# Probability-by-value products of two batches issued alternately, with one joint wait before the second half

**Profile.** The page is one execution under the profiler, slowest core; times in us unless marked ns, Lnnn a source line. Parts: engine busy times, 40 slices in busy tenths (PEclk is TensorE's granted clock), DMA queues, the critical chain, the costliest instruction groups (busy, mean ns, idle before and its releaser), DMA issues.

```text
span 1991.4 us, 35578 instructions
## 1 busy us (share of the span) xinstructions
PE 1830.7 (92%) x12177; PEld 1599.0 (80%) x12177; DVE 1452.3 (73%) x3066; ACT 915.3 (46%) x1853; POOL 742.0 (37%) x575
## 2 busy tenths in 40 slices
PE   6899999999999966989999999998899897999998
PEld 6788888888888765877788877877787786888887
DVE  4367776777676767777877777787777786878876
ACT  4333434343334354654555555455555543444443
POOL 0011101110111045544554544455554442666565
PEclk8899999999999987998889999899999997999999
DMA  4000110101010310000000000000000013111100
GB/s 158 1 25 27 36 31 27 31 29 34 24 37 16 133 32 1 9 9 17 17 8 16 16 16 8 16 16 8 16 16 16 9 45 103 33 33 33 63 12 22
DMA packets 60249, 59.50 MB, mean 30 GB/s; under 512 B 4152, under 2 KB 58768, under 8 KB 59664
## 3 DMA queue, kind: packets, MB, share of 16 engines
q1 hardware_dynamic: 60176, 58.55, 9.4%
HBM read 41.75 MB, written 16.78 MB: 29 GB/s over the span
## 4 chain that ended last, share of the span: by engine, by line
PE 66%; DVE 20%; issue 6%; ACT 6%; POOL 1%; DMA 1%; DVEq 0%; ACTq 0%; SPq 0%; POOLq 0%
PE b_proj L423 22%; PE b_score L423 16%; PE b_out L423 16%; PE b_pv L423 8%; DVE mask_rot L1360 4%; PE b_pv L636 2%; ACT qT L839 2%; DVE qT L1358 2%; DVE U L1177 2%; ACT mask_rot L839 2%; DVE rs_y L239 1%; ACT prob L950 1%; DVE rs_t L236 1%; DVE rs_t L237 1%; PE b_misc L501 1%
## 5 line engine op out<-in xcount | busy, mean ns | idle before, releaser
L423 PE MATMUL b_proj<-hT,weights 128*128 128x256 f32 x3456 | 437.1, 286 | 8.0 <-ACT qT L839 6.4
L423 PEld LDWEIGHTS b_proj<-hT,weights 128*128 128x128 f32 x3456 | 424.0, 193 | 11.8 <-ACT qT L839 7.0
L423 PE MATMUL b_out<-weights,U 128*128 128x512 f32 (+1 forms) x2048 | 397.9, 348 | 3.3 <-DVE summed L1326 3.3
L423 PEld LDWEIGHTS b_out<-weights,U 128*128 128x128 f32 x2048 | 315.7, 190 | 78.3 <-issue 16.3
L1607 POOL TENSOR_TENSOR prob<-prob,sm 128x512 f32<-128x512 f32 x128 | 139.1, 1108 | 512.7 <-DVE sm L1296 415.1
L423 PE MATMUL b_score<-k_blocks,qT 128*128 128x128 f32 x2048 | 277.1, 291 | 0.0
L423 PEld LDWEIGHTS b_score<-k_blocks,qT 128*128 128x128 f32 x2048 | 251.7, 200 | 31.1 <-issue 31.1
L1177 DVE TENSOR_TENSOR U<-b_pv,U 128x512 fp32r<-128x512 f32 x256 | 164.7, 685 | 99.3 <-ACT U L839 98.0
L1632 POOL TENSOR_TENSOR qT<-qT,mask_rot 64x512 f32<-64x512 f32 x128 | 180.8, 1412 | 129.4 <-DVE mask_rot L1360 128.1
L839 ACT ACTIVATE U<-b_pv 128x512 fp32r<-128x512 f32 x256 | 139.5, 596 | 141.1 <-PE b_pv L423 140.3
L839 ACT ACTIVATE mask_rot<-qT 32x512 f32<-32x512 f32 x224 | 140.8, 629 | 58.6 <-DVE mask_rot L1360 55.4
(11 more groups left out here) (156 smaller groups left out, 2771.4 us busy)
## 6 DMA issues: line engine op xcount, KB each, us to landing
xin<-in_x_dram SPq DMA_DIRECT2D x16, 256.0 KB, 2.8
res<-in_x_dram SPq DMA_DIRECT2D x16, 256.0 KB, 2.8
x_scratch<-summed SPq DMA_DIRECT2D x32, 128.0 KB, 1.8
y_scratch<-ln_out SPq DMA_DIRECT2D x32, 128.0 KB, 1.9
xin<-y_scratch SPq DMA_DIRECT2D x16, 256.0 KB, 2.7
res<-y_scratch SPq DMA_DIRECT2D x16, 256.0 KB, 2.8
y_scratch<-summed SPq DMA_DIRECT2D x32, 128.0 KB, 1.8
k_blocks<-y_scratch SPq DMA_DIRECT2D x8, 512.0 KB, 4.8
```

What stands on the lines that cost most here:

```text
L423: return nc.tensor.matmul(dst, lhsT, rhs, start=start, stop=stop, skip_group_check=True)
```

**Starting point.**

| | before |
|---|---|
| time, median of 3 runs | 1992.91 us (1992.52 to 1994.37) |
| span of the profiled execution | 1991.4 us |
| TensorE matmul (PE) busy | 1830.7 us, 92% |
| TensorE weight load (PEld) busy | 1599.0 us, 80% |
| VectorE (DVE) busy | 1452.3 us, 73% |
| ScalarE (ACT) busy | 915.3 us, 46% |
| GpSimd (POOL) busy | 742.0 us, 37% |
| `b_pv<-PT,V` matmuls | 1152, 153.5 us busy, mean 338 ns |
| window 60 to 560 us (cross-attention) | PE busy 489.31 of 500 us, clock 0.99 |
| window 640 to 1660 us (self-attention) | PE busy 912.09 of 1020 us, clock 0.92 |

**Task.**

```python
# cross-attention: 16 heads on 8 key/value heads of 128
attn = softmax(q k^T / sqrt(128));  out = einsum('bhts,bhsd->bhtd', attn, v);  x = x + out @ Wo
# self-attention: 16 heads on 4 key/value heads of 128, causal
attn = softmax(scores);             o = einsum('bhqk,bhkd->bhqd', attn, v);    x1 = res + o @ wo
# then, per token, 2 of 8 experts:  x1 + moe(rmsnorm(x1))
```

**Change tried.** Before, the three matmuls (or, in the self-attention, the twice three) of batch 0 are issued, then those of batch 1. After, the two batches take turns: for each column block and each of the three parts, the matmul of batch 0 and then that of batch 1. The matmuls, their operands and their banks are the same. In the second half TensorE no longer waits for `U` of batch 0 ahead of batch 0 and for `U` of batch 1 ahead of batch 1, but once for both ahead of the first. Each batch still signals on its own last matmul.

```diff
-                for b in range(2):
-                    if half == 1:
-                        pe.wait_ge(s["u_hi"], 4 * n + b + 1)
-                        pe.wait_ge(s["u_lo"], 4 * n + b + 1)
-                    rows = slice(b * S, (b + 1) * S)
-                    if ph == CROSS:
-                        last = mm3(b_pv[b][:], lambda l: V[rows, t, l, 0:DV],
-                                   lambda l: PT[rows, l, half * 512:(half + 1) * 512], first=True, final=True)
-                    else:
-                        for a in range(2):
-                            c, kv = half * 512 + a * 256, half * 2 + a
-                            last = mm3(b_pv[b][:, a * 256:(a + 1) * 256],
-                                       lambda l: V[rows, t, l, kv * HD:(kv + 1) * HD],
-                                       lambda l: PT[rows, l, c:c + 256], first=True, final=True)
-                    last.then_inc(s["pv_ps"], 1)
+                if half == 1:
+                    pe.wait_ge(s["u_hi"], 4 * n + 2)
+                    pe.wait_ge(s["u_lo"], 4 * n + 2)
+                width = 512 if ph == CROSS else 256
+                for a in range(512 // width):
+                    c = half * 512 + a * width
+                    d = slice(0, DV) if ph == CROSS else slice((half * 2 + a) * HD, (half * 2 + a + 1) * HD)
+                    for i, (lv, lp) in enumerate(((0, 0), (0, 1), (1, 0))):
+                        for b in range(2):
+                            rows = slice(b * S, (b + 1) * S)
+                            last = mm(b_pv[b][:, a * width:(a + 1) * width], V[rows, t, lv, d],
+                                      PT[rows, lp, c:c + width], start=i == 0, stop=i == 2)
+                            if i == 2 and a == 512 // width - 1:
+                                last.then_inc(s["pv_ps"], 1)
```

**Outcome.** About level: a run takes 0.14% more time than it did.

The kernel with the change takes 1996.87 us (median of 20 runs, 1991.38 to 1999.51); the kernel before 1993.62 us (20 runs). The ratio is 1.0014, 95% interval 1.0008 to 1.0021. So the change is worth nothing, at most a few us of loss.

The account below looks back on a forecast made before the run. TensorE was taken to bound the kernel around the change. Cross-attention 5 us plus 7 kept of the self-attention's 19 gave 12 us of gain: 1981 us, 8 times in 10 between 1968 and 1991.

Parts of the forecast that it names:

- The bound: Around the change TensorE sets the pace: busy 489.31 of 500 us in the cross-attention window, 912.09 of 1020 in the self-attention.
- The cross-attention's 5 us: Cross-attention: products of half 0 fall from 0.90 to about 0.75 us, gaining 0.15 us on 32 tiles; half 1 nothing.
- The self-attention's products: Self-attention: alternating batches overlap in pairs, 1.26 us falling towards 0.75; half 0 gains up to 0.5 us, 16 us in all.
- The small term for half 1: Self-attention, half 1: about 0.1 us gained, 3 us in all, since the output projection behind it waits for the sum.
- the 19 us: Self-attention: 16 us from half 0 plus 3 from half 1; the larger part lost to longer ScalarE and VectorE waits, 7 kept.
- The way to the other side: Batch 0's last product later, so copies into `U`, joint wait and next transposes later: 0.1 us on 64 tiles, giving 1999 us.

**Why the prediction was wrong.**

**The bound.** The prediction forecast 12 us of gain because TensorE bounds the kernel around the change. In the cross-attention its busy share, 489 of 500 us, still says so; no run tested it. In the self-attention the step failed: there VectorE's chain of work sets when a tile can go on. Shown by relieving VectorE: with three quarters of its rotation products left out and TensorE's matmuls the same, the program fell from 1995.24 to 1870.37 us, and an even tile, which had held 4.5 us of TensorE waits in 31.50 us, took 22.97 us with none. In that kernel the new order shortened 25 tiles of the self-attention by 5.0 us; with VectorE's work whole it lengthened them by 1.1, and when measured again shortened them by 0.1. A busy share of 89% was read as a bound, though the waits for ScalarE and VectorE in every group of two tiles were seen. It is a mean of an odd tile in which TensorE was busy throughout (26.58 of 26.58 us) and an even one with long waits (27.01 of 31.50). Even in the odd tile nothing was gained, since VectorE's `U` came 4.37 us after the first product in either order and half 1 had to wait for it. Freed TensorE time therefore turned into TensorE waits: those for `q_factor`, `U` and the sum grew by 41.0 us, that for `qT` fell by 8.7, together from 87.0 to 119.3 us. About 7 us of this growth is waiting that the products' records held before. This is the main cause of the missing gain.

**The cross-attention's 5 us.** They came from charging 0.29 ns a column against an estimate of 0.245 for perfect overlap. The group took 0.90 us before and 0.89 after: the old order had nothing left to give there. TensorE already ran batch 1's products beside batch 0's: the six started in three pairs, the two of a pair 0.01 us apart or less, although the program issues batch 0's three first. This step of the sum was wrong outright.

**The self-attention's products.** The mechanism was right, and only the size was a little high: neighbours on different halves of the partitions overlap, and a group went from 1.25 to 0.91 us, 0.34 gained where up to 0.5 was estimated. The Trainium skill, "TensorE: Matmul & The Clock Gate", Part 3, says that matmuls with a short contraction placed in distinct row groups run concurrently. The trace agrees in the self-attention (12 products of 256 columns in 0.91 us), and shows that in the cross-attention the grouped order gets the same overlap. The small term for half 1 was right in kind: with VectorE relieved half 1 gained 0.02 to 0.06 us, since the projection behind it waits for the sum.

**What was kept of the 19 us.** The prediction expected later waits to take most of the self-attention's 19 us and kept 7, a share that no row gave. Nothing was left, for three reasons that the traces show. The consumer waits for batch 0's last product alone, and alternation does not bring that forward: in an even tile it starts 0.70 us after the first product and ScalarE's copy 1.01 us after it in both orders. From there VectorE's work to the next tile's transposes takes 6.50 us in both, and it had only 0.19 us to spare. And in the even tile TensorE ran the V projection at its 1.2 GHz level for longer (granted clock 0.53 instead of 0.58 in one such tile), 5.23 instead of 4.89 us on average (5.08 when the change was measured again).

**The way to the other side.** The prediction feared 0.1 us on 64 tiles through later copies and the joint wait. The copies were not later. The joint wait does hold TensorE (20.4 us of waits for `U`), but with one wait for each batch the hold only moves in between the batches (8.8 us of waits, and 11.8 us more in the products' records), and put into the old order alone the joint wait measured 0.9998 (0.9981 to 1.0015), no cost.

**What stays open.** The change measured 1.0014 once and 1.0003 the second time; the alternation with a wait for each batch 0.9984, and the alternation in the self-attention alone 0.9986, these two on another chip than the second measurement. The tiles of the traces do not account for these differences of up to 6 us. The profiled executions differ most in the stretches between and after the attentions, by 3 to 5 us, where TensorE's clock fell or rose at other times. Whether a kernel lands there by its own timing or by chance was not settled. Nor was it tried how much of the even tile the clock costs by itself.

**What to carry to other kernels.**

Before pricing time saved on a busy engine, follow one period of the loop and ask which engine's work ends last ahead of the next period; a share of 89% beside regular waits is not yet a bound, and it can be the mean of a stage with no slack and one with much. When reordering independent matmuls, look at which of their results is consumed first: if it does not come earlier, the consumer's chain does not move. Compute the rate of the group before in each stage separately, since one stage may already have the overlap that the reordering is to give. And a fall of busy time, or of one wait, is not a gain by itself: a wait can move in and out of the records of a group.

**What the hardware did that was not expected.**

Small VectorE operations stretch when GpSimd runs. In the kernel after, ahead of `q_factor`, the reciprocal-root steps on 128x8 elements:

```profile
1145.30 2.67 POOL L1624 TENSOR_TENSOR mask_rot<-qT,sin_all 32x512 f32<-32x512 f32 x2 [1.53 <-ACT qT L838]
1145.44 1.18 DVE L236 TENSOR_TENSOR rs_t<-rs_y 128x8 f32<-128x8 f32 x1
...
1146.65 0.17 DVE L237 SCALAR_TENSOR_TENSOR rs_t<-rs_t,rs_v 128x8 f32<-128x8 f32 x1
1146.85 1.14 DVE L239 SCALAR_TENSOR_TENSOR rs_y<-rs_t,rs_y 128x8 f32<-128x8 f32 x1
...
1151.54 0.16 DVE L1262 TENSOR_SCALAR q_factor<-rs_y 128x4 f32<-128x4 f32 x1
```

Such a step takes 0.17 us alone and 1.14 to 1.18 us when it has to wait for a product of GpSimd of 1.3 us to end: the first GpSimd product ended at 1146.59 us, the step that started beside it at 1146.62. The Trainium skill, "SBUF — State Buffer", section "Who interferes with whom", says that a VectorE instruction with two SBUF inputs contends with a GpSimd instruction that reads SBUF, that the ports they share are an exclusive lock, and that issue order decides which of the two is blocked. The trace agrees with its 0.17 and 1.18 us: GpSimd's product had started first, at 1145.30 us.

With the change GpSimd's rotation comes earlier relative to this chain, 1.65 us after its start (1145.30 - 1143.65) where it was 3.30 (1142.66 - 1139.36). It does not hit more of VectorE's steps, but other ones. In each of twelve even tiles four VectorE instructions took over 1 us in either kernel. Before, three of the four were `diag`, `q_factor` and `xn` in eight of these tiles; in the other four, and in all twelve with the change, all four stand ahead of them. So `q_factor` was ready 41.2 us after the odd tile's start on average, 40.6 before, and TensorE's wait for it grew from 28.7 to 48.8 us. Yet the chain as a whole was not slowed: VectorE came to `mx`, on which the next probabilities and behind them ScalarE's `qT` wait, 14.97 us after the even tile's start with the change and 15.14 before. A wait that grows by 20 us need not lie on the path either.
